# Routed experts of a mixture-of-experts layer computed on gathered tiles of 256 pairs instead of on all tokens

## What was changed

The routed experts are computed on gathered rows. During attention, VectorE, one small operation a step (`dispatch`), gives each pair a slot in a list in which an expert's pairs stand together, padded to multiples of 256: 47 tiles of 256 slots, which is 8192/256 and 15 more for the padding. A running count over tokens comes from two matmuls. GpSimd scatters the token numbers into the list with 64 indirect DMAs, between the sixth pair of heads' weights and the seventh's. It also makes a bf16 copy in HBM of all expert weights, 72 DMAs, one every sixth attention step from the second pair of heads' weights on, and a bf16 copy of the normalized rows in layer 0. The adds of the bias `bv1` to `yacc` move from early attention to the first tiles.

In the last stage a tile loads 256 rows and its expert's weights by indirect DMA, transposes the rows on TensorE, and computes gate, up and down; its rows of output go to HBM. The shared expert's work (`shared`, now four groups of two blocks) is spread between the tiles' parts. At the end four rows are gathered for every token and summed on TensorE with diagonal matrices of the combine weights, in the PSUM bank that also takes the last shared group's down product.

```diff
+NTL = 47
+WROW = 6144
...
+    SH = 3 * 48 + 8
+
+    def sh_done(h):
+        units, q = 3.42 * (h + 1), 0
+        while q < SH and (units >= (4 if q % 48 < 16 else 1) or h == 2 * NTL - 1):
+            units -= 4 if q % 48 < 16 else 1
+            q += 1
+        return q
+
+    def ups(q):
+
+        return sum(min(16, max(0, q - 48 * G)) for G in range(4))
+
+    def sh_half(h):
+        return range(sh_done(h - 1) if h else 0, sh_done(h))
+
+    def sh_item(q):
+
+        G, k = q // 48, q % 48
+        return (G, 16 * G + k, None) if k < 16 else (G, None, 32 * G + k - 16)
...
+        def pack(n):
+
+            D, c = n // 3, (n % 3) * 2048
+            e.dma_start(out=wall_r[D][:, c:c + 2048], in_=Hd["wall"].ap()[D * 128:(D + 1) * 128, c:c + 2048]).then_inc(
+                pk_r if D < 16 else pk_s, 16)
+
+        def xn_store(t):
+            e.wait_ge(d_xf, t + 1)
+            e.dma_start(out=xn_d.ap()[t * 128:(t + 1) * 128, :], in_=xn1f).then_inc(xn_st, 16)
...
             e.dma_start(out=wqp[hp % 2], in_=wq1_r[hp]).then_inc(wq_ld[hp % 2], 16)
-            if hp == 1:
+
+            for n in range(10 * hp - 10, 10 * hp) if hp else ():
+                e.wait_ge(a_ex, 4 + 6 * n)
+                pack(n)
+            if hp == 5:
+
+                e.wait_ge(d_dsp, 1)
+                e.wait_ge(li_st, 16)
+                e.wait_ge(jp_ld, 32)
+                for n in range(64):
+                    e.indirect_dma_start(out=list_d.ap(), out_offset=bass.IndirectOffsetOnAxis(ap=slotk[:, n:n + 1], axis=0),
+                                         in_=tokid[:, n % 16:n % 16 + 1], in_offset=None).then_inc(tl_st, 16)
+        for n in range(70, 72):
+            e.wait_ge(a_ex, 4 + 6 * n)
+            pack(n)
+
+        e.wait_ge(pk_r, 16 * 48)
+        e.wait_ge(xn_st, 16 * NT)
+        def rows(j):
+            if j == 0:
+                e.wait_ge(p_kq, 64)
+                e.wait_ge(ix_ld, 16)
+            if j >= 2:
+                e.wait_ge(p_trr, 2 * (j - 1))
+            for b in range(2):
+                e.indirect_dma_start(out=xg[j % 2][:, b, :], out_offset=None, in_=xn_d.ap(),
+                                     in_offset=bass.IndirectOffsetOnAxis(ap=idx[:, 2 * j + b:2 * j + b + 1], axis=0)).then_inc(xg_ld[j % 2], 16)
+
+        rows(0)
+        rows(1)
+        for j in range(NTL):
+
+            if 1 <= j < NTL - 1:
+                rows(j + 1)
+            if j == 0:
+                e.wait_ge(d_bm, 448)
+            elif j == 1:
+                e.wait_ge(d_bm, 512)
+            else:
+                e.wait_ge(p_dnr, 4 * (j - 1))
+            e.indirect_dma_start(out=wt[j % 2], out_offset=None, in_=wall_d.ap()[0:16 * 128, :],
+                                 in_offset=bass.IndirectOffsetOnAxis(ap=widx[:, j:j + 1], axis=0)).then_inc(wt_ld[j % 2], 16)
+            if j == 1:
                 e.wait_ge(bv1_ld, 16)
-                e.wait_ge(ya_ld, 16 * NT)
-                for t in range(NT):
+                e.wait_ge(d_ya, 32)
+            if 1 <= j <= 8:
+                for t in range(2 * j - 2, 2 * j):
                     e.tensor_tensor(yacc[:, t, :], yacc[:, t, :], bv1b, ALU.add).then_inc(g_yb, 1)
 
-        e.wait_ge(d_bm, 448)
-        e.wait_ge(p_kq, 64)
-        for D in range(ND):
-            G, j = D // 4, D % 4
-            x = D - 8
-            if D >= 3:
-                e.wait_ge(p_up, 8 * (D - 2))
-            if D == 0:
-
-                e.dma_start(out=wg[1], in_=sgw_r[1]).then_inc(g_ld[1], 16)
-                e.dma_start(out=wu[1], in_=suw_r[1]).then_inc(u_ld[1], 16)
-            if D != 1:
-                e.dma_start(out=wg[D % 3], in_=sgw_r[D] if D < 8 else gw_r[x]).then_inc(g_ld[D % 3], 16)
-                e.dma_start(out=wu[D % 3], in_=suw_r[D] if D < 8 else uw_r[x]).then_inc(u_ld[D % 3], 16)
-            if D == 0:
-                e.wait_ge(d_ya, 32)
-            if G >= 2 and j == 0:
-                e.wait_ge(p_dn, 32 * (G - 1))
-            e.dma_start(out=wd[G % 2][:, 2 * j:2 * j + 2, :], in_=sdw_r[D] if D < 8 else dw_r[x]).then_inc(d_ld[D % 8], 16)
+        e.wait_ge(os_st[0], 16 * 24)
+        e.wait_ge(os_st[1], 16 * 23)
+        e.wait_ge(p_trr, 2 * NTL)
+        e.wait_ge(g_yb, NT)
+        for t in range(NT):
+            if t >= 3:
+                e.wait_ge(p_fin, 2 * (t - 2))
+            for k in range(4):
+                e.indirect_dma_start(out=cg[t % 3][k], out_offset=None, in_=os_d.ap(),
+                                     in_offset=bass.IndirectOffsetOnAxis(ap=slotk[:, k * 16 + t:k * 16 + t + 1], axis=0)).then_inc(cg_ld[t % 3], 16)
...
+        e.matmul(bank(6)[:, 0:256], tri3[:, 0:128], Mb, start=True, stop=True)
+        e.matmul(bank(6)[:, 256:512], onesb, Mb, start=True, stop=True).then_inc(p_pf, 1)
+        e.wait_ge(d_pf, 1)
...
     def pe_moe(e):
+        def tr(j, b):
+            e.wait_ge(xg_ld[j % 2], 32 * (j // 2 + 1))
+            e.wait_ge(a_tre, 2 * j + b)
+            for ci in range(8):
+                m = e.transpose(bankb(3)[:, ci * 128:(ci + 1) * 128], xg[j % 2][:, b, ci * 128:(ci + 1) * 128], ident_bf[:])
+            m.then_inc(p_trr, 1)
+
+        def gu(j):
+            e.wait_ge(wt_ld[j % 2], 16 * (j // 2 + 1))
+            e.wait_ge(a_tre, 2 * j + 2)
+            for which, done, left in ((0, p_gr, a_sir), (1, p_ur, d_hr)):
+                e.wait_ge(left, j)
+                for hc in range(2):
+                    for ci in range(8):
+                        c = which * 2048 + ci * 256 + hc * 128
+                        m = e.matmul(bank(4 + which)[:, hc * 256:(hc + 1) * 256], wt[j % 2][:, c:c + 128], xgT[:, ci, :],
+                                     start=(ci == 0), stop=(ci == 7))
+                m.then_inc(done, 1)
+
+        def dn(j, b):
+            for hf in range(2):
+                e.wait_ge(a_dn if hf == 0 else d_dnr, 2 * j + b)
+                if b == 0 and hf == 0:
+                    e.wait_ge(d_hr, j + 1)
+                for hc in range(2):
+                    c = 4096 + hc * 1024 + hf * 512
+                    m = e.matmul(bank(6 + hf), hr[:, hc * 256 + b * 128:hc * 256 + (b + 1) * 128], wt[j % 2][:, c:c + 512],
+                                 start=(hc == 0), stop=(hc == 1))
+                m.then_inc(p_dnr, 1)
+
+        def shared(q):
+            G, i, n = sh_item(q)
+            if i is not None:
+                tb, k = (i // 4) % 4, i % 4
+                D = 2 * G + k // 2
+                e.wait_ge(sg_ld[D % 2], 16 * (D // 2 + 1))
+                e.wait_ge(su_ld[D % 2], 16 * (D // 2 + 1))
+                for which, w, done, left in ((0, wgs[D % 2], p_gs, a_sis), (1, wus[D % 2], p_us, d_hs)):
+                    e.wait_ge(left, i)
+                    for ci in range(8):
+                        m = e.matmul(bank(which), w[:, ci, (k % 2) * 128:(k % 2 + 1) * 128], xnT[:, ci, tb * 512:(tb + 1) * 512],
+                                     start=(ci == 0), stop=(ci == 7))
+                    m.then_inc(done, 1)
+            else:
+                t, hf = (n // 2) % NT, n % 2
+                e.wait_ge(sd_ld[G % 2], 32 * (G // 2 + 1))
+                e.wait_ge(d_hs, 16 * G + 4 * (t // 4) + 4)
+                e.wait_ge(d_sd, n)
+                for k in range(4):
+                    m = e.matmul(bank(2), hid[:, k, t * 128:(t + 1) * 128], wds[G % 2][:, k, hf * 512:(hf + 1) * 512],
+                                 start=(k == 0), stop=(k == 3))
+                m.then_inc(p_sdn, 1)
+
         e.wait_ge(a_ex, 512)
         e.wait_ge(d_oe, 64)
         e.wait_ge(d_ot, 32)
-        for G in range(6):
-            for k in range(8):
-                D = G * 4 + k // 2
-                if k % 2 == 0:
-                    e.wait_ge(g_ld[D % 3], 16 * (D // 3 + 1))
-                    e.wait_ge(u_ld[D % 3], 16 * (D // 3 + 1))
-                for tb in range(4):
-                    i = (G * 8 + k) * 4 + tb
-                    if i >= 3:
-                        e.wait_ge(d_h, i - 2)
-                    for which, w, done in ((0, wg[D % 3], p_ga), (1, wu[D % 3], p_up)):
-                        for ci in range(8):
-                            m = e.matmul(bank(2 * (i % 3) + which), w[:, ci, (k % 2) * 128:(k % 2 + 1) * 128],
-                                         xnT[:, ci, tb * 512:(tb + 1) * 512], start=(ci == 0), stop=(ci == 7))
-                        m.then_inc(done, 1)
-            for j in range(4):
-                e.wait_ge(d_ld[(G * 4 + j) % 8], 16 * (G // 2 + 1))
-            for t in range(NT):
-                e.wait_ge(d_h, 32 * G + 28 + t // 4 + 1)
-                for hf in range(2):
-                    n = (G * NT + t) * 2 + hf
-                    if n >= 2:
-                        e.wait_ge(d_dn, n - 1)
-                    for k in range(8):
-                        m = e.matmul(bank(6 + n % 2), hid[:, k, t * 128:(t + 1) * 128], wd[G % 2][:, k, hf * 512:(hf + 1) * 512],
-                                     start=(k == 0), stop=(k == 7))
```

(151 more changed lines are left out.)

284 lines of the change are left out of this document (184 added, 100 removed).

## The program it belongs to

```python
    xn = _layernorm(x, axis=-1)
    x = x + _L1_attn_ref(xn, ...) + _L1_ffn_ref(xn, ...)
...
        E = 16; G = 4; K = 4; TOPK_GROUP = 2      # C = 1024, H = 256, HS = 2048
        sg = xf @ shared_gate_w.T
        su = xf @ shared_up_w.T
        shared_out = jax.nn.silu(sg) * su @ shared_down_w.T
        topk_idx, w, _scores = _route(xf, router_w, correction_bias)
        combine = jnp.zeros((S, E), xf.dtype).at[jnp.arange(S)[:, None], topk_idx].add(w)
        g = jnp.einsum('sc,ech->esh', xf, gate_w)
        u = jnp.einsum('sc,ech->esh', xf, up_w)
        h = jax.nn.silu(g) * u
        hw = h * combine.T[:, :, None]
        routed = jnp.einsum('esh,ehc->sc', hw, down_w)
        return (shared_out + routed).reshape(B, T, C)
```

## The kernel as it stood

| | us |
|---|---|
| median of 3 runs (lowest, highest) | 2276.04 (2246.49, 2280.38) |
| the profiled execution's own time | 2238.59 |
| its span (slowest core, 7) | 2236.8 |
| V of layer 1 begins | 526.7 |
| last of layer 1's first key and query products ends | 598.7 |
| mixture of experts begins on TensorE | 1236.6 |
| one attention step, 700 to 1230 (530 us for 452 exponentials) | 1.17 |

### One profiled run, no edit

The page is one execution under the profiler, slowest core; times in us unless marked ns, Lnnn a source line. Parts: engine busy times, 40 slices in busy tenths (PEclk is TensorE's granted clock), DMA queues, the critical chain, the costliest instruction groups (busy, mean ns, idle before and its releaser), DMA issues.

```text
span 2236.8 us, 31806 instructions; the slowest of 8 cores (2230.6 to 2236.8 us)
## 1 busy us (share of the span) xinstructions
PE 2067.5 (92%) x10642; PEld 886.5 (40%) x10642; DVE 1129.1 (50%) x1953; ACT 916.2 (41%) x1189; POOL 226.6 (10%) x181
## 2 busy tenths in 40 slices
PE   2799888888969999999999999999999999999999
PEld 1344444544312232232222444444444444444444
DVE  5462377765397777777778213213333334333333
ACT  3445466653348888888889110110110110110110
POOL 3310122210070000000000100000000000000000
PEclk9899999999979999999999999999999999999999
DMA  7223411234512021101002542232242242242203
GB/s 192 52 51 54 85 67 67 73 89 84 175 23 47 2 46 47 47 1 47 37 9 30 94 57 29 29 57 29 38 76 38 38 76 38 38 76 38 39 9 151
DMA packets 99355, 127.31 MB, mean 57 GB/s; under 512 B 22144, under 2 KB 71680, under 8 KB 99072
## 3 DMA queue, kind: packets, MB, share of 16 engines
q0 software_dynamic: 79888, 54.80, 18.3%
q1 hardware_dynamic: 19312, 70.48, 9.5%
HBM read 163.08 MB, written 16.98 MB: 80 GB/s over the span
## 4 chain that ended last, share of the span: by engine, by line
PE 81%; DVE 6%; ACT 5%; issue 5%; DMA 2%; DVEq 0%; POOL 0%; ACTq 0%; POOLq 0%; SPq 0%
PE ps L749 30%; PE ps L761 15%; PE ps L666 9%; PE ps L652 5%; PE ps L447 5%; PE ps L638 5%; ACT arena L929 4%; PE ps L550 3%; PE ps L424 3%; PE ps L692 3%; DVE arena L1237 2%; PE ps L559 1%; DMA arena<-WvT 1%; PE ps L576 1%; DVE arena L1023 1%
## 5 line engine op out<-in xcount | busy, mean ns | idle before, releaser
L749 PE MATMUL ps<-arena 128*128 128x512 bf16 x3072 | 665.7, 380 | 1.5 <-DVE arena L1218 1.5
L929 ACT ACTIVATE arena<-ps 128x1024 bf16<-128x1024 f32 x512 | 508.5, 1027 | 120.3 <-PE ps L652 111.0
L844 ACT ACTIVATE arena<-ps 128x512 bf16<-128x512 f32 x192 | 114.8, 598 | 820.4 <-PE ps L749 820.4
L749 PEld LDWEIGHTS ps<-arena 128*128 128x128 bf16 x3072 | 300.9, 98 | 365.1 <-issue 3.8
L1237 DVE TENSOR_TENSOR arena<-arena 128x1024 bf16<-128x1024 bf16 x512 | 373.3, 748 | 140.4 <-ACT arena L929 139.9
L666 PE MATMUL ps<-arena 128*65 128x512 bf16 x1024 | 329.3, 405 | 35.2 <-DVE arena L1237 35.2
L761 PE MATMUL ps<-arena 128*128 128x512 bf16 x1536 | 332.5, 379 | 0.0
L1261 DVE TENSOR_TENSOR arena<-arena,ps 128x512 bf16<-128x512 bf16 x128 | 87.9, 687 | 288.5 <-PE ps L749 288.5
L1274 DVE TENSOR_TENSOR arena<-arena,ps 128x512 f32<-128x512 f32 x192 | 131.9, 687 | 197.5 <-PE ps L761 197.5
L652 PE MATMUL ps<-arena 64*128 64x512 bf16 x1024 | 205.9, 398 | 19.1 <-DVE arena L1198 15.3
L761 PEld LDWEIGHTS ps<-arena 128*128 128x128 bf16 x1536 | 150.3, 98 | 181.2
(11 more groups left out here) (143 smaller groups left out, 1534.9 us busy)
## 6 DMA issues: line engine op xcount, KB each, us to landing
arena<-x SPq DMA_DIRECT2D x32, 512.0 KB, 4.2
arena<-erel_d SPq DMA_DIRECT2D x16, 992.0 KB, 9.5
x_d<-arena SPq DMA_DIRECT2D x16, 512.0 KB, 2.7
arena<-x_d SPq DMA_DIRECT2D x16, 512.0 KB, 13.3
arena<-cmb_d SPq DMA_DIRECT2D x16, 512.0 KB, 8.2
arena<-gate_w POOLq DMA_DIRECT2D x16, 512.0 KB, 10.5
arena<-up_w POOLq DMA_DIRECT2D x16, 512.0 KB, 12.3
arena<-down_w POOLq DMA_DIRECT2D x16, 512.0 KB, 13.9
```

Source lines behind the costliest of these rows:

```text
L749: m = e.matmul(bank(2 * (i % 3) + which), w[:, ci, (k % 2) * 128:(k % 2 + 1) * 128], xnT[:, ci, tb * 512:(tb + 1) * 512], start=(ci == 0), ...
L844: e.activation(sg[i % 4], bank(2 * (i % 3)), AF.Silu).then_inc(a_si, 1)
L929: e.activation(attn[s % 4], ps[:, (s % 2) * 1024:(s % 2) * 1024 + 1024], AF.Exp).then_inc(a_ex, 1)
```

## On the chip

New time over old: 0.944, so faster.

The changed kernel takes 2133.28 us (median of 4 runs, 2110.77 to 2240.41) against 2261.40 us before: it is faster by 5.6%, ratio 0.944 with a 95% interval of 0.926 to 0.961. The ratio compares undisturbed executions, the medians all of them. The profiled execution took 2129.0 us, with core spans of 2092 to 2127 us.

What follows compares the result with a forecast made beforehand. The prediction took the last stage as bound by columns TensorE streams: 2,238 - 325 + 55 + 25 + 5 - 25 + 18 + 45 = 2,036 us. It said 2,045, the median lying above the profiled run; range 1,985 to 2,130.

Steps and rivals of the forecast that it cites:

- the 64 scatters of token numbers: Attention, GpSimd: scatters standing ahead of the next head pair's weights need 58 us plus landing, against 30 available; stall 45 us.
- the experts' stage, put at 240 us shorter: Last stage: 325 us less streaming, giving back 55 for the bank, 25 at the end, 5 for opening loads.
- the forecast sum: Whole kernel: 2,238 - 325 + 55 + 25 + 5 - 25 + 18 + 45 = 2,036 us.
- The step that failed: Attention: pricing 64 scatters at the 0.9 us of an issue, 58 us plus landing, for a 45 us stall.
- the forecast mechanism: Attention: scatters on GpSimd stand ahead of a head pair's weights, so one stall of 45 us.
- The other two terms: Attention: moving GpSimd's adds away returns 25 us; the dispatch arithmetic costs perhaps 18 us.
- The slow bias products: Attention: GpSimd's sixteen adds slow the bias product to 2.33 us against 0.687; moving them away returns 25 us.
- The dispatch arithmetic: Attention: a hundred small VectorE operations cost perhaps 18 us.
- The single bank of the shared down products: Experts' stage: 96 products each wait for a 0.687 us add; about 70 back to back, 0.8 us each, some 55 us.
- The end: After the last store: 64 blocks gathered through GpSimd, one after another, 25 us; the final sum's 128 matmuls, 27 us, counted separately.
- A tile: Experts' stage: matmuls of 3.4 and 1.7 us plus 16 transposes, 1.3 us: 6.4 us a tile, 303 in all.
- The way to a slower kernel: Experts' stage: gathered weights take 20 us to land, 47 tiles wait 6 us each, 2,320 us; slower by over 2%: 0.04.

## Looking back

### Why the direction was right and the forecast time too short

**What made the kernel faster.** The experts' stage was bound by the columns that TensorE streams, and gathering cuts them. Before, 4,608 matmuls of 512 columns filled 1000 us with next to no wait, and 3,072 of them were routed, 664 us at 0.216 us each. Now 47 gathered tiles do that work. When 15 of the 47 tiles were left out, the stage shrank by 106 us on the core that sets the time (85 to 107 on the eight), 7.1 us a tile, so that 47 cost some 333 us, an estimate from this run. (The waits of TensorE for the shared products' bank grew by 9 us in the same run; with them a tile costs up to 7.7 us.) That is the main cause of the gain: the routed products cost 300 to 331 us less. Of it 191 us are left in the stage, after 28 us for the 128 matmuls of the final sum and the losses told below, and 109 us in the span of the slowest core, since attention grew by 80 us.

**Where the forecast went wrong.** It said 2045 us, with 2130 as the upper end, and the median is 2133.28 us. Two terms of its sum were too small: the 64 scatters of token numbers, put at 45 us, cost attention 86 us on the slowest core, and the experts' stage, put at 240 us shorter, is 191 us shorter. These are 41 and 49 of the 91 us by which the forecast sum, 2036 us, lies below the profiled span of 2127 us.

**Attention.** It was forecast to grow by 38 us, and grew by 80 on the slowest core.
- The step that failed is the price of the scatters. Without any scatter, attention took 606 to 624 us on the eight cores, against 680 to 711 with them: 60 to 96 us a core.
- On one die the forecast mechanism was right and its term too small. It took one standstill, for weights asked for behind the scatters (those of the seventh pair of heads, which the forecast called the sixth), with 0.9 us for each of 64 scatters. A scatter takes 0.98 us and 0.28 us more until the next, 79 us for all. TensorE on one core of the second die then waited 65.8 us for the weights. When the weights of that pair and the next were asked for ahead of what held them, attention on the die at full pace took 623 to 630 us, against 683 to 685 on such a die in the changed kernel.
- On the other die a mechanism acts that the forecast lacked: its cores take a step of attention only every 13 us while the scatters are issued, without waiting for weights. The core that sets the time in the profiled execution was on that die, and so with the order cured the slowest core still had a span of 2127 us. Why it happens stays open.
- The other two terms were about right. The slow bias products, 2.33 us beside GpSimd's adds, are gone (0.687 us, 512 times). The dispatch arithmetic took part of that back: between 650 and 800 us, four of five cores took 8 to 18 steps of attention fewer than before, at 1.17 us a step 9 to 21 us, where the forecast had 18. The forecast was 7 us shorter, net; without scatters attention is between 1 us longer and 23 us shorter than before, core by core. The 72 weight copies were still made in that run and cost attention nothing that can be seen: from 800 to 1200 us one core computed 342 exponentials at a DMA share of 0.59, against 341 at 0.16 before the change.

**The experts' stage.** It was forecast 240 us shorter and is 191 us shorter.
- The single bank of the shared down products was seen and priced too low, at 55 us. TensorE waits 64.2 us in it. It also loses clock: before the change the stage ran at a granted clock of 1.00, and now at 0.96 between 1330 and 1900 us, as an estimate 23 us (0.04 of 570). With two banks the clock was 0.99 to 1.00 between 1350 and 1820 us on all cores and the stage 27 to 71 us shorter, core by core, although 24 to 29 us came back as a wait for ScalarE's copy of the transposes. The ratio to the kernel before went from 0.944 to 0.921. The forecast had priced all columns at full clock.
- The end was priced at 25 us over its matmuls and costs 44: 120 us from the last tile's work, less 76 us of matmuls. The missed part is that VectorE builds the diagonal matrices only there, a wait of 15.35 us. The waits for gathers are 17.9 us, and the granted clock there was 0.87.
- A tile was priced at 6.4 us and measured at 7.1 (333 us for 47, against 303). Its transposes came cheaper, 0.44 us for eight instead of 0.66, or 21 us less over 47 tiles, so that the rest of a tile was dearer than its columns; the lower clock is part of that.
- The forecast gave 983 us to the 4,608 matmuls of before, but at its own 0.216 us each they make 995, and the stage had taken 1000. Its shared and routed products come from the same smaller figure, so that the slip moves the difference by only 4 us.
- The bank, the end and the tiles, as read here, overlap in the clock and can't be added up to the 49 us exactly.

**The way to a slower kernel** that was named, weights that land in 20 us and make every tile wait, didn't come: TensorE waited 5.4 us in all for gathered weights on the slowest core, although the stage now moves 200 GB/s.

### What to carry to other kernels

Where a stage is bound by TensorE's columns, gathering the rows pays by the columns cut; count for each tile its waits too, here 7.1 us for 6.1 us of columns. Many tiny indirect DMAs are to be priced by what else stands in their queue, not by the issuing engine's time alone: ask which later load stands behind them, and after a reorder ask the same for the next load, because the backlog moves on. A PSUM bank that is used again at once costs its eviction each time, and here it cost granted clock as well, 0.96 against 1.00. At the end of a stage, look first for work that is done only there, such as the diagonal matrices, whose buffers lie over those of the tiles' weights.

### What the runs showed that wasn't expected

- While 64 scatters of 128 four-byte words are issued, the cores of one die, not always the same one, run attention at one step in 13 us, and those of the other at full pace. In the profiled execution of the changed kernel it was cores 0 to 3, in those of the four other kernels that issue them in a row cores 4 to 7. During it the profile names "issue" or an unknown queue as releaser, and the DMA share on core 3 between 980 and 1060 us was 0.05. With the scatters two at a time between weight copies it was on no core. What holds the engines stays open; no run here separates it.
- Four-byte scatters slow a queue beyond their bytes: with 17 of them between the copies, 2.73 MB in 60 us at a busy share of 0.85, against 4.68 MB at 0.55 without. The Trainium skill, page "DMA: Bandwidth & Descriptors", section "Specifications", says that transfers below 512 bytes are done as a read, a change and a write. The trace agrees with small transfers being dear, and no run here shows the mechanism.
- Where all indices of the row gathers named the same row, the weights landed later: the queue was 65.5% busy for 82.47 MB between 1300 and 1900 us on core 4, against 49.8% for 82.47 MB in a stretch of 570 us with spread rows, and TensorE waited 29.7 us for weights.
- Behind three waits of about 1 us each for the single bank, the granted clock fell from 1.00 to about 0.55: four matmuls of 512 columns took 1.02 us before and 1.87 us after. With two banks in place of one, the clock stayed at 0.99 to 1.00.
- Transposes of 128x128 bf16 run at 0.055 us each in a row of eight (0.44 us from the first to the next matmul), where the first stage's rows gave 0.083.
